# Reordering GpSimd and VectorE work between the last attention slot and the expert loop

### What does this kernel compute?

```python
def _L0_attn_ref(x, qkv, o_proj, gamma, beta):       # called on layernorm(x)
    x_norm = (x - mu) / jnp.sqrt(var + EPS) * gamma + beta
    q, k, v = x_norm @ qkv[:, :KEY], x_norm @ qkv[:, KEY:2 * KEY], x_norm @ qkv[:, 2 * KEY:]
    scores = jnp.einsum('bsk,btk->bst', q, k) * scale
    attn = jax.nn.softmax(jnp.where(causal[None], scores, -jnp.inf), axis=-1)
    return attn @ v @ o_proj + x

def _L0_ffn_ref(hidden_states, ...):                 # called on layernorm(x)
    x = hidden_states.reshape(-1, orig_shape[-1])
    shared = _silu_and_mul(x @ shared_gate_up_w.T) @ shared_down_w.T
    shared = shared * jax.nn.sigmoid(x @ shared_gate_w.T)
    probs = jax.nn.softmax(x @ gate_w.T, axis=-1)
    routing_weights, selected_experts = jax.lax.top_k(probs, TOP_K)
    for e in range(E):                               # 8 experts, inner width 176
        w_e = jnp.where(selected_experts == e, routing_weights, 0.0).sum(-1)
        combined = combined + w_e[:, None] * (_silu_and_mul(x @ w13[e].T) @ w2[e].T)
    return shared + combined

x = x + _L0_attn_ref(_layernorm(x), ...)
x = x + _L0_ffn_ref(_layernorm(x), ...)
```

### What was edited?

On GpSimd the clearing of a block of `w2s` moves from ahead of the first of two scatters to the end of the stretch, the first weight half moves behind both scatters, and one of three lo halves (`h_lo` of unit 2) leaves GpSimd. VectorE makes that lo half (`h_lo_end(f, 2)`) after `block_table_a`; its `block_table_b` moves from the end to between units 4 and 5, and `table_rows` to behind unit 5, ahead of the last two lo halves. TensorE transposes the table before the down projection of f = 13 instead of between its halves. Counts that the engines wait for follow.

```diff
--- before.py
+++ after.py
@@ -266,8 +266,8 @@
             self.before = UNITS * f + u - ring + 1
             units, rest = divmod(self.before, UNITS)
             self.lo_before = (UNITS - 1) * units + min(rest, UNITS - 1)
-            if (f, u) == (SOON - 1, UNITS - 1) or late:
-                self.lo_before -= min(2, max(0, self.before - UNITS * (SOON - 1) - 3))
+            self.lo_on_dve = min(3, max(0, self.before - UNITS * (SOON - 1) - 2)) if f >= SOON - 1 else 0
+            self.lo_before -= self.lo_on_dve
 
         def down(self, t):
             if self.late:
@@ -543,9 +543,9 @@
             def down(f, t):
 
                 at = Unit(f)
-                wait(pe, "hlo_done", (UNITS - 1) * (f + 1) - (2 if f >= SOON - 1 else 0))
+                wait(pe, "hlo_done", (UNITS - 1) * (f + 1) - (3 if f >= SOON - 1 else 0))
                 if f == SOON - 1:
-                    wait(pe, "hlo_end", 2)
+                    wait(pe, "hlo_end", 3)
                 wait(pe, "hlast_done", f + 1)
                 if not at.late:
                     s = f + LATE + 2
@@ -831,10 +831,10 @@
                     skip_runtime_bounds_check_because=MADE_ON_CHIP)
                 return values
 
-            down(SOON - 1, 0)
             pe.wait_ge(sem("blocks_done"), 1)
             pe.transpose(s_banks[0][0:1, P:2 * P], tw[:, 0:1], identf[:, :])
             pe.transpose(s_banks[0][0:1, 2 * P:3 * P], tw[:, 3:4], identf[:, :]).then_inc(sem("table_tp"), 1)
+            down(SOON - 1, 0)
             down(SOON - 1, 1)
             pe.wait_ge(sem("table_done"), 1)
             experts = [*experts_of(0, RING)]
@@ -1368,8 +1368,7 @@
                 at = Unit(f, u)
                 m = 64 if u == UNITS - 1 else P
                 wait(dve, "hlo_done", at.lo_before)
-                if (f, u) == (SOON - 1, UNITS - 1):
-                    wait(dve, "hlo_end", 1)
+                wait(dve, "hlo_end", at.lo_on_dve)
                 wait(dve, "hhi_done", at.before)
                 wait(dve, "ha_done", UNITS * f + u + 1)
                 up = at.g[64:P, 0:256] if u == UNITS - 1 else at.g[:, 256:512]
@@ -1576,15 +1575,16 @@
                 unit_a(f, 3)
                 unit_b(f, 3)
                 block_table_a()
+                h_lo_end(f, 2)
                 unit_a(f, 4)
                 unit_b(f, 4)
                 h_lo_end(f, 3)
+                block_table_b()
                 unit_a(f, 5)
                 unit_b(f, 5)
+                table_rows()
                 h_lo_end(f, 4)
                 last_lo(f)
-                block_table_b()
-                table_rows()
                 shared_sum(f, 0)
                 shared_sum(f, 1)
                 for n in range(N_W13 + 4, NW):
@@ -1849,19 +1849,14 @@
                     slot(b, j)
             y_pow(B, 0)
             y_lo(B, 0)
+            scatter(B, 0)
+            h_lo(SOON - 1, 0)
+            h_lo(SOON - 1, 1)
+            scatter(B, 1)
+            w2_turn(0, 4)
             zeros = w2s[64:P, 1, :, 1, :]
             pool.wait_ge(sem("pv_done"), 2 * NP)
-            pool.wait_ge(sem("y16lo_done"), NP)
             pool.memset(zeros.bitcast(f32), 0.0).then_inc(sem("w2_zeroed"), 1)
-            pool.wait_ge(sem("w2_zeroed"), 1)
-            scatter(B, 0)
-            h_lo(SOON - 1, 0)
-            pool.wait_ge(sem("hlo_done"), (UNITS - 1) * (SOON - 1) + 1)
-            w2_turn(0, 1)
-            h_lo(SOON - 1, 1)
-            h_lo(SOON - 1, 2)
-            scatter(B, 1)
-            w2_turn(1, 4)
 
             def scatter_block(n, u):
```

### What does the profiler show before the change?

One profiled execution on the slowest core, in us unless ns is written; L12 is line 12 of the kernel. 1 busy time (PEld: TensorE's weight loads), 2 busy tenths in 40 slices (PEclk: granted clock), 3 DMA queues, 4 the chain that ended last, 5 costly groups with the idle time before them and its releaser, 6 DMA issues. The chain is left out here.

```text
span 644.7 us, 14990 instructions
## 1 busy us (share of the span) xinstructions
PE 576.3 (89%) x4467; PEld 534.4 (83%) x4467; DVE 509.3 (79%) x1725; ACT 297.8 (46%) x711; POOL 303.3 (47%) x429
## 2 busy tenths in 40 slices
PE   5767689989999989999988999966999999999987
PEld 4647589879999889899987999855899999999982
DVE  4768778889787779797888987776688888888795
ACT  2453364553544545445454453333455555555421
POOL 3323343644525446344364454265255555565632
PEclk9678899999999989999999999997899999999989
DMA  5215530220110202102011012134675555554398
GB/s 182 58 31 168 172 96 2 89 69 22 67 34 34 82 9 89 44 25 66 9 59 39 13 52 77 41 98 115 185 226 158 141 165 146 150 164 133 109 385 339
DMA packets 46100, 66.74 MB, mean 104 GB/s; under 512 B 6224, under 2 KB 33360, under 8 KB 45904
## 3 DMA queue, kind: packets, MB, share of 16 engines
q1 hardware_dynamic: 39504, 47.97, 24.9%
q0 software_dynamic: 6528, 17.90, 7.7%
HBM read 36.40 MB, written 30.50 MB: 104 GB/s over the span
## 5 line engine op out<-in xcount | busy, mean ns | idle before, releaser
L236 PE MATMUL bank<-yT,wG 128*128 128x256 f32 x924 | 122.4, 285 | 7.0 <-DVE h L1376 6.5
L236 PEld LDWEIGHTS bank<-yT,wG 128*128 128x128 f32 x924 | 113.9, 190 | 10.4 <-issue 9.7
L1872 POOL DMA_INDIRECT exp_tab<-eo,rows x72 | 70.9, 984 | 30.4 <-issue 26.3
L236 PE MATMUL probsT<-wE,rT 128*128 x432 | 82.4, 327 | 0.5 <-ACT rT L1098 0.5
L1766 POOL DMA_INDIRECT row_tab<-y,di x64 | 62.8, 981 | 17.6 <-issue 17.5
L236 PEld LDWEIGHTS probsT<-wE,rT 128*128 128x128 f32 x432 | 69.4, 191 | 0.7 <-issue 0.7
L1752 POOL TENSOR_TENSOR hT<-h,hT 128x256 fp32r<-128x256 f32 x68 | 50.1, 743 | 38.3 <-ACT hT L992 37.8
L236 PE MATMUL probsT<-wS,hT 128*128 128x256 f32 x420 | 58.5, 293 | 9.7 <-issue 6.8
L992 ACT ACTIVATE hT<-h 128x256 fp32r<-128x256 f32 x84 | 35.0, 417 | 61.6 <-DVE h L1376 61.4
L236 PEld LDWEIGHTS probsT<-wS,hT 128*128 128x128 f32 x420 | 54.0, 197 | 10.8 <-issue 10.7
L1730 POOL TENSOR_TENSOR xT<-xg,xT 128x512 fp32r<-128x512 f32 x16 | 21.3, 1331 | 87.0 <-ACT xT L959 87.0
(11 more groups left out here) (220 smaller groups left out, 1251.7 us busy)
## 6 DMA issues: line engine op xcount, KB each, us to landing
rows<-row_tab SPq DMA_DIRECT2D x72, 129.0 KB, 2.2
cx<-exp_tab SPq DMA_DIRECT2D x32, 256.0 KB, 5.7
x_in<-x SPq DMA_DIRECT2D x16, 256.0 KB, 3.4
xs_tab<-x SPq DMA_DIRECT2D x16, 256.0 KB, 2.2
acc<-xs_tab SPq DMA_DIRECT2D x16, 256.0 KB, 3.3
out<-acc SPq DMA_DIRECT2D x16, 256.0 KB, 4.6
stage<-w SPq DMA_DIRECT2D x8, 352.0 KB, 3.3
stage<-wgu SPq DMA_DIRECT2D x4, 352.0 KB, 5.2
```

Of the source, the lines that this page charges most:

```text
L236: ins = pe.matmul(dst, lhs(a), rhs(b), start=first and n == 0, stop=last and n == 2)
L1872: pool.indirect_dma_start(out=exp_tab, out_offset=bass.IndirectOffsetOnAxis(ap=rows[:, u, :].bitcast(i32)[:, D:D + 1], axis=0), in_=eo[:, ...
```

### How long did it take before?

| | |
|---|---|
| median of 3 runs | 646.39 us (646.1 to 648.35) |
| the profiled execution | 646.43 us, its span 644.7 us |
| TensorE busy (matmul) | 576.3 us, 89% of the span |
| VectorE busy | 509.3 us, 79% |
| GpSimd busy | 303.3 us, 47% |
| ScalarE busy | 297.8 us, 46% |

### What did the forecast say?

Between last slot and first expert a chain of waits, no full engine, sets the pace. Row transposes 1.6 us earlier and first expert products 0.9 us quicker give 2.5 us, carried by the loop: 643.9 us, range 642.3 to 646.2.

### Did it help?

Run time stayed within half a per cent, down by 0.31%.

| | before | after |
|---|---|---|
| median of 20 runs each | 646.25 us | 644.77 us |
| ratio, 95% interval | | 0.9969 (0.9956 to 0.9982) |
| the profiled execution, its span | 646.43, 644.7 us | 645.41, 643.6 us |
| TensorE busy, VectorE busy | 576.3, 509.3 us | 576.0, 507.7 us |
| GpSimd busy | 303.3 us | 303.2 us |

The change takes 2.0 us off by the ratio (0.31%; by the interval 1.2 to 2.8 us); the two medians lie 1.5 us apart, the means of the 20 runs 2.1. The work is the same, it only stands elsewhere.

What follows compares the result with a forecast made beforehand.

Steps and rivals of the forecast that it cites:

- Upstream about 1 us, because weight halves leave the chain: Between last slot and first expert: two collisions of VectorE's small operations with GpSimd's weight halves go, about 1 us gained.
- The clearing moves from a place where GpSimd waited anyway: GpSimd's 2.08 us clearing leaves a place where GpSimd then waited for VectorE anyway, to behind the weight halves, near 448 to 450.5.
- The third lo half falls into time in which VectorE idled: On VectorE, the lo half taken over from GpSimd falls into 0.9 us in which VectorE idled.
- That projection starts 0.6 us later: TensorE's last early shared down projection starts some 0.6 us later, near 443.5, behind table part (2.6, 1.9 without collisions) and copy (0.4).
- The 2.94 us wait for rows goes away: Behind the projection, rows are there by 448, so TensorE goes on near 450.2 instead of 451.81: 1.6 us earlier.
- The first expert products run quicker, 0.9 us: Without TensorE's idle stretch, the first six expert products take less than 1.96 us; 0.9 us put on that.
- Register loads stand between the projection and the row transposes: TensorE's projection ends near 449.5; with its register loads it goes on almost at once, at about 450.2.
- The loop carries the gain to the end: The expert loop behind the first products carries the 2.5 us to the kernel's end.
- the clock: At TensorE's first expert products: without the idle stretch they run quicker than 1.96 us for six, by 0.9 us.
- The rival that was named: Table work and fresh weight-half collisions hold the last unit 3 us, not 1.6; register loads open, no clock won: 647.5; slower 0.06.

### Why the forecast had the right size but the wrong account

The kernel became 0.31% faster, 2.0 us; 2.5 us had been forecast. **The main cause is GpSimd's new order** (both scatters first, then the weight halves, the clearing last). With that order alone the time fell to 0.9961 of before (0.9946 to 0.9977). With the early table alone (the table's second part, its copy and TensorE's two transposes moved ahead) it stayed at 1.0004 (0.9990 to 1.0017). The gain begins in VectorE's routing chain, the small operations behind the last slot. The first product of VectorE behind that chain starts 14.93 to 14.97 us after the last slot's second batch-norm statistics in the four traces with the new order, and 16.36 to 16.39 in the three with the old one: 1.42 us that repeat to 0.04. These statistics are the mark from which all times below count. Five operations of the chain were stretched beside GpSimd's before, by 2.4 us together; after, it is three, by 1.0.

- *Upstream about 1 us, because weight halves leave the chain.* The size was 1.42 us, and the halves are the smaller part: with one of them put back between the lo halves, 0.44 us were lost (one trace).
- *The clearing moves from a place where GpSimd waited anyway.* This is the step that failed. GpSimd's wait behind the clearing was there because the clearing had held VectorE: a copy of 0.17 us took 1.86 until the clearing's end, and the scatter waits for numbers that VectorE works out behind that copy. Without the clearing there, the scatter starts 6.58 us behind the mark (425.78 less 419.20) instead of 7.55 (424.94 less 417.39), and GpSimd's first lo half behind it 11.80 instead of 13.09. The lo halves then meet less of the routing chain: with one weight half put back, so that only the clearing and its waits differed there, the product still came 0.98 us earlier than before. In the routing chain itself the held time vanished in a wait for TensorE (its reduction of line 1312 starts 9.67 us behind the mark before and 9.68 after), which is why it looked free.
- *The third lo half falls into time in which VectorE idled.* VectorE lost only 0.06 us to it up to the last unit. But GpSimd, rid of it, began its weight halves 1.5 us earlier, beside VectorE's last two lo halves: these took 0.89 and 0.84 us instead of 0.43 and 0.44, and TensorE's last shared down projection started 0.92 us later (one trace with the new order alone, one with the third lo half moved too).
- *That projection starts 0.6 us later.* It started 27.05 and 26.07 us behind the mark in two traces, 25.49 and 25.33 before: 1.56 and 0.74 later. The term that was too small is the table's second part, sized at 1.9 us: 2.99 in the first trace and 2.54 in the second, for weight halves now stand next to it. With one half back in its old place and the next one held until 444.32 us it took 1.51.
- *The 2.94 us wait for rows goes away.* It went, but not all of it was the kernel's to win: in a second trace of the kernel before, the first load landed after 2.06 us instead of 3.7 and TensorE waited 1.29 and 0.79 us. And the early table, which removes the wait, pays for it: with it alone the projection started 27.29 us behind the mark, 1.8 to 2.0 later than before, and TensorE then waited 0.62 us for VectorE in the first expert block (0.70 with the whole change), a wait that the forecast did not have. Nothing is left, as the time of the early table alone says.
- *The first expert products run quicker, 0.9 us.* They took 1.22 us after and 1.96 before, but 1.24 in the second trace of the kernel before. It is no effect of the change.
- *Register loads stand between the projection and the row transposes.* They cost nothing: each took under 1.1 us, the first from 449.8 on, beneath the second half of the projection, and the row transposes followed it without idle time.
- *The loop carries the gain to the end.* In the changed kernel, yes. With GpSimd's order alone a new wait of 1.48 us in the tenth block took part of the earlier start, when the first reload of a row buffer came 6.7 us after its issue behind six large transfers.

So the size came out near the forecast in part by luck: two terms that were counted too high (the row wait and the clock) stood in for two that were counted too low or not at all (the clearing and the collisions' full size). The rival that was named, table work and fresh collisions that hold the last unit by 3 us, did occur in that part: the last unit began 24.56 and 23.58 us behind the mark, and 21.14 in the changed kernel without the early table. It is a part of what makes the early table worth nothing; the register loads that the rival left in the open stayed hidden.

Still open: why the first row load landed after 3.7 us in one execution of the kernel before and after 2.06 in another, and whether the early table and the third lo half cost time beside the new order (0.9969 with both, 0.9961 without either, 0.9979 with the lo half alone; the intervals overlap).

### What carries over to other kernels?

When GpSimd works beside a chain of small VectorE operations, read the durations of the small ones: 0.17 us that became 0.6 or 1.9 is the cost of what runs on GpSimd at that moment, and an idle stretch of GpSimd just behind its own bulk work may be of that work's making. Moving bulk work is only a gain if no other chain stands where it goes, and taking work off an engine moves what it does next. Before a wait of one trace is counted as a gain, look at a second trace of the same kernel, and try each part of a change alone.

### What did the runs show of the hardware?

A clearing that only writes held a VectorE copy of 128x4 elements for 1.86 us, eleven times its 0.17, and GpSimd's lo and weight halves of 0.74 us held two-input operations and small scalar ones, 0.16 to 0.18 us alone, to 0.55 to 0.70. A reduction in the midst of a lo half (line 1335 at 432.65) still took 0.17 us. The Trainium skill, page "SBUF — State Buffer", section "Who interferes with whom", says that VectorE and GpSimd share one pair of ports which one of them holds for a whole instruction, that copies and scalar operations can need it and two-input operations need its read side, and that a reduction never does; this trace agrees, with 1.86 us for the copy, 0.57 for the two-input operation and 0.17 for the reduction.

The same program ran the same products at different clocks. Two traces of the kernel before, busy times from 455 to 465 us with the granted clock in the first figure behind the engines, first trace and then the second:

```profile
455.00:465.00 10.00, 9.86 (x77) 8.99 (x76) 6.85 (x21) 5.37 (x14) 2.35 (x4) 0.91 0.63 160
```

```profile
455.00:465.00 10.00, 9.85 (x83) 8.95 (x82) 8.09 (x25) 5.65 (x16) 3.70 (x7) 1.00 0.67 178
```

From 455 to 465 us the granted clock averaged 0.91 of 2.4 GHz in one, so part of the stretch was at the lower level of 1.2 GHz, and 1.00 in the other. Ahead of it TensorE had stood idle for 2.94 us in the first trace, for 1.29 and 0.79 in the second. At the first expert products the two are 1.66 us apart, counted from the last slot's second batch-norm statistics (35.70 and 34.04 us), and at the 21st expert block 2.79 (80.10 and 77.31), more than the change is worth.
